# Experts in blocks of two sizes: 82 of 384 choices and 16 of 128, in place of 92 of 384

**Trace summary.** How to read it: one execution, slowest core, us unless ns; L and a number is a source line. 1 busy time by engine, 2 the same in 40 slices (tenths; PEclk the granted TensorE clock), 3 DMA queues, 4 the chain that set the end, 5 groups by cost and what they waited for, 6 DMA issues and landing times.

```text
span 1550.5 us, 30886 instructions
## 1 busy us (share of the span) xinstructions
PE 1455.9 (94%) x9278; PEld 1411.6 (91%) x9278; DVE 1102.9 (71%) x3112; ACT 963.1 (62%) x2133; POOL 1137.6 (73%) x907
## 2 busy tenths in 40 slices
PE   5899999899991599999999999999999999999996
PEld 5799898799981599999999999999999999999996
DVE  3589999789887476767666666666666667676764
ACT  1578888678771366666666666656565656565663
POOL 2127777677776388878888888878888888887885
PEclk9899999999995699999999999999999999999998
DMA  1356886344533244454544444445444445444443
GB/s 41 117 142 127 147 146 132 79 92 92 96 77 66 65 94 105 94 105 95 105 96 103 101 97 105 94 99 101 106 91 107 93 106 96 104 95 104 94 104 49
DMA packets 171975, 153.64 MB, mean 99 GB/s; under 512 B 56498, under 2 KB 148529, under 8 KB 171810
## 3 DMA queue, kind: packets, MB, share of 16 engines
q0 software_dynamic: 60160, 63.58, 25.9%
q1 hardware_dynamic: 111650, 88.08, 22.1%
HBM read 56.90 MB, written 58.49 MB: 74 GB/s over the span
## 4 chain that ended last, share of the span: by engine, by line
PE 66%; issue 0%; DMA 0%; POOL 0%; SPq 0%; DVE 0%; ACT 0%; POOLq 0%
PE ps_hid L1421 31%; PE ps_y L1432 21%; PE ps_y L1434 9%; PE ps_xT L1406 4%; POOL out L1320 0%; DMA xrow<-normalized_tokens,tab 0%; DMA tab<-slot_table 0%; SPq L1289 0%; SPq L1286 0%; DVE xmain_lo L1364 0%; SPq L1294 0%; ACT xmain_hi L1329 0%; DVE xrest_lo L1365 0%; SPq L1284 0%; DVE yrow L1393 0%
## 5 line engine op out<-in xcount | busy, mean ns | idle before, releaser
L1320 POOL DMA_INDIRECT out<-yrow,tab x276 | 438.2, 1588 | 124.2 <-issue 106.8
L1432 PE MATMUL ps_y<-wout,hid_hi 128*128 128x384 f32 x1656 | 483.4, 362 | 0.0
L1308 POOL DMA_INDIRECT xrow<-normalized_tokens,tab x276 | 385.1, 1395 | 100.8 <-issue 73.2
L1385 DVE SCALAR_TENSOR_TENSOR hid_lo<-ps_hid,hid_hi 128x384 fp32r<-128x384 f32 x552 | 307.7, 557 | 197.6 <-ACT hid_hi L1350 197.6
L1434 PE MATMUL ps_y<-wout,hid_lo 128*128 128x192 f32 x1656 | 414.6, 250 | 0.0
L1350 ACT ACTIVATE hid_hi<-ps_hid 128x384 fp32r<-128x384 f32 x552 | 271.3, 491 | 221.9 <-PE ps_hid L1421 221.8
L1434 PEld LDWEIGHTS ps_y<-wout,hid_lo 128*128 128x128 f32 x1656 | 316.4, 191 | 0.0
L1432 PEld LDWEIGHTS ps_y<-wout,hid_hi 128*128 128x128 f32 x1656 | 311.0, 188 | 0.0
L1033 POOL DMA_INDIRECT slot_table<-entry,idx x224 | 224.4, 1002 | 68.8 <-issue 65.9
L1358 ACT ACTIVATE yrow<-ps_y,tab 128x192 f32<-128x192 f32 x276 | 116.3, 421 | 160.4 <-PE ps_y L1434 159.0
L1421 PE MATMUL ps_hid<-xmain_hi,wmain_hi 128*128 128x384 f32 x552 | 187.7, 340 | 2.1 <-DVE xrest_lo L1365 2.1
(11 more groups left out here) (285 smaller groups left out, 2703.4 us busy)
## 6 DMA issues: line engine op xcount, KB each, us to landing
wrest<-wi_rest_all SPq DMA_DIRECT2D x92, 384.0 KB, 3.0
out<-h SPq DMA_DIRECT2D x64, 192.0 KB, 4.6
normalized_tokens<-xn SPq DMA_DIRECT2D x64, 192.0 KB
p<-in_x SPq DMA_DIRECT2D x127, 64.0 KB
wo_all<-in_L_ffn_wo SPq DMA_DIRECT2D x8, 576.0 KB
xrow<-normalized_tokens,tab POOLq DMA_INDIRECT x276, 3.3
out<-yrow,tab POOLq DMA_INDIRECT x276, 3.6
normalized_tokens<-xn SPq DMA_DIRECT2D x64, 64.0 KB
```

The lines of the kernel that those rows point to most:

```text
L1308: pool.indirect_dma_start(xrow[:, b % 3, j, :], None, xs_dram, bass.IndirectOffsetOnAxis(ap=tab[:, b % 4, j, 0:1].bitcast(I32), axis=0), b ...
L1320: pool.indirect_dma_start(out, bass.IndirectOffsetOnAxis(ap=tab[:, b % 4, j, 0:1].bitcast(I32), axis=0), yrow[:, b % 2, j, :], None, bound ...
L1385: dve.scalar_tensor_tensor(hid[1][:, f, :], ps_h[:, f % 3, 0:TB], 0.0, hid[0][:, f, :].bitcast(F32), ALU.max, ALU.subtract).then_inc(h_lo, 1)
L1432: pe.matmul(ps_y[:, j, 0:2 * D], slots_f[0], wout[:, b % 2, f, :, :].rearrange("p h d -> p (h d)"), start=(f == 0), stop=False)
```

**Old kernel.**

| what | value |
|---|---|
| time before, median of 3 runs | 1552.02 us (1550.24 to 1552.66) |
| the profiled execution | 1552.16 us, span 1550.5 us |
| busy: PE, DVE, ACT, POOL | 94%, 71%, 62%, 73% |
| chain that ended last, hidden-layer matmuls L1421 | 31% |
| the same, output matmuls L1432 and L1434 | 21% and 9% |
| first hidden tile of the expert stage done, by the timeline | about 527 us after the start |

**Computes.**

```python
B, T, D, F = (8, 256, 192, 768)   # shapes of the expert weights: D=192, F=768, 8 experts, top 2
logits = jnp.einsum('gsd,de->gse', xg.astype(jnp.float32), w_router.astype(jnp.float32))
probs = jax.nn.softmax(logits, axis=-1)
gate, idx = jax.lax.top_k(probs, TOP_K)
...
prio_se = prio.max(axis=2)                 # place of a token in its expert's queue, per group
dispatch = jax.nn.one_hot(prio_se, C, dtype=x.dtype)   # C = 318 places for a group and expert
combine = dispatch * gate_se[..., None].astype(x.dtype)
expert_in = jnp.einsum('gsec,gsd->egcd', dispatch, xg)
h = jax.nn.relu(jnp.einsum('egcd,edf->egcf', expert_in, wi))
expert_out = jnp.einsum('egcf,efd->egcd', h, wo)
out = jnp.einsum('gsec,egcd->gsd', combine, expert_out)
```

**Modification.** The remainders of the experts (up to 127 choices past a multiple of 128 each) are counted in sub-blocks of 128. There are at most 262 of them in all. 82 blocks take three sub-blocks each, 16 blocks take one each, and the small ones come last. Every block still converts the full weights of its expert. The slot table is read through six buffers in place of four, and the list is computed with one block to a partition, so each operation works on 8 experts by 128 partitions, in place of one partition with 92 x 8 elements.

```diff
@@ -34,7 +34,11 @@
 PER_EXPERT = -(-G * C // TB)
 ECAP = PER_EXPERT * TB
 BLOCKS_ALL = E * PER_EXPERT + 1
-NB = (2 * G * S + E * (TB - 1)) // TB
+SUBS = (2 * G * S + E * 127) // 128
+NBIG = (SUBS - E * (J - 1)) // J
+NSMALL = max(SUBS - J * NBIG, E * (J - 1))
+NB = NBIG + NSMALL
+NTAB = 6
 FT = F // 128
 DW = 256
 SCALE = float(D) ** -0.5
...
@@ -1203,29 +1221,44 @@
 
         n = [0]
 
-        def step(ins):
+        def step(ins, go_on=False):
             n[0] += 1
             ins.then_inc(self.list_steps, 1)
-            dve.wait_ge(self.list_steps, n[0])
+            if not go_on:
+                dve.wait_ge(self.list_steps, n[0])
 
         dve.wait_ge(self.route, G * STEPS)
-        step(dve.tensor_tensor(self.more[:], self.spread(self.base[0:1, :], PER_EXPERT), self.thr[:], ALU.is_gt))
-        step(dve.tensor_reduce(self.cum[0][:, 8:16], self.more[:], AX.X, ALU.add))
-        for i, d in enumerate((1, 2, 4)):
-            src, dst = self.cum[i % 2], self.cum[1 - i % 2]
-            step(dve.tensor_tensor(dst[:, 8:16], src[:, 8:16], src[:, 8 - d:16 - d], ALU.add))
-        ends = self.cum[1][:, 8:16].unsqueeze(1).to_broadcast([1, NB, E])
-        step(dve.tensor_tensor(self.ge[:], self.spread(self.num[:], E), ends, ALU.is_ge))
-        step(dve.tensor_reduce(self.eb[:], self.ge[:], AX.X, ALU.add))
-        step(dve.tensor_tensor(self.ge_ends[:], self.ge[:], ends, ALU.mult))
-        step(dve.tensor_reduce(self.cb[:], self.ge_ends[:], AX.X, ALU.max))
-        step(dve.tensor_tensor(self.cb[:], self.num[:], self.cb[:], ALU.subtract))
-        step(dve.tensor_scalar(self.cb[:], self.cb[:], float(TB), None, ALU.mult))
-        step(dve.scalar_tensor_tensor(self.cb[:], self.eb[:], float(ECAP), self.cb[:], ALU.mult, ALU.add))
-        step(dve.tensor_scalar(self.out_lists.row[:], self.cb[:], float(E * ECAP), None, ALU.min))
+        step(dve.tensor_scalar(self.is_big[:], self.num[:], float(NBIG), None, ALU.is_lt), True)
+        step(dve.tensor_tensor(self.more[:], self.spread(self.base[:], J * PER_EXPERT), self.thr[:], ALU.is_gt))
+        step(dve.tensor_scalar(self.size[:], self.is_big[:], float(TB - 128), 128.0, ALU.mult, ALU.add), True)
+        step(dve.tensor_scalar(self.skip[:], self.is_big[:], -float(TB), float(TB), ALU.mult, ALU.add), True)
+        step(dve.tensor_scalar(self.numb[:], self.is_big[:], float(NBIG), -float(NBIG), ALU.mult, ALU.add), True)
+        step(dve.tensor_reduce(self.big[0][:, 8:16], self.more[:, :, J - 1::J], AX.X, ALU.add), True)
+        step(dve.tensor_reduce(self.subs[:], self.more[:], AX.X, ALU.add))
+        step(dve.tensor_tensor(self.numb[:], self.numb[:], self.num[:], ALU.add))
+        for src, dst, d in ((0, 1, 1), (1, 2, 2), (2, 1, 4)):
+            step(dve.tensor_tensor(self.big[dst][:, 8:16], self.big[src][:, 8:16], self.big[src][:, 8 - d:16 - d], ALU.add))
+        step(dve.tensor_scalar(self.left[:], self.big[1][:, 7:15], -1.0, float(NBIG), ALU.mult, ALU.add))
+        step(dve.scalar_tensor_tensor(self.used[:], self.left[:], 0.0, self.big[0][:, 8:16], ALU.max, ALU.min))
+        step(dve.scalar_tensor_tensor(self.small[0][:, 8:16], self.used[:], -float(J), self.subs[:], ALU.mult, ALU.add))
+        for src, dst, d in ((0, 1, 1), (1, 2, 2), (2, 1, 4)):
+            step(dve.tensor_tensor(self.small[dst][:, 8:16], self.small[src][:, 8:16], self.small[src][:, 8 - d:16 - d],
+                                   ALU.add))
+        step(dve.tensor_tensor(self.cum[:], self.big[1][:], self.small[1][:], ALU.subtract), True)
+        step(dve.scalar_tensor_tensor(self.rows[:], self.used[:], self.skip[:], self.rows[:], ALU.mult, ALU.add))
+        step(dve.scalar_tensor_tensor(self.cum[:], self.cum[:], self.is_big[:], self.small[1][:], ALU.mult, ALU.add))
+        step(dve.tensor_scalar(self.past[:], self.cum[:, 8:16], self.numb[:], None, ALU.is_le), True)
+        step(dve.scalar_tensor_tensor(self.offs[:], self.cum[:, 7:15], self.size[:], self.rows[:], ALU.mult, ALU.subtract))
+        step(dve.tensor_reduce(self.eb[:], self.past[:], AX.X, ALU.add))
+        step(dve.tensor_scalar(self.past[:], self.names[:], self.eb[:], None, ALU.is_equal), True)
+        step(dve.tensor_scalar(self.spill[:], self.eb[:], float(E), float(E * ECAP), ALU.is_ge, ALU.mult))
+        step(dve.tensor_tensor(self.offs[:], self.offs[:], self.past[:], ALU.mult), True)
         step(dve.tensor_scalar(self.eb[:], self.eb[:], float(E - 1), None, ALU.min))
+        step(dve.tensor_reduce(self.at[:], self.offs[:], AX.X, ALU.add))
+        step(dve.scalar_tensor_tensor(self.at[:], self.numb[:], self.size[:], self.at[:], ALU.mult, ALU.subtract))
         dve.tensor_scalar(self.out_lists.wi_at[:], self.eb[:], float(F), None, ALU.mult)
-        dve.tensor_scalar(self.out_lists.wo_at[:], self.eb[:], float(FT * D), None, ALU.mult).then_inc(self.lists_ready, 1)
+        dve.tensor_scalar(self.out_lists.wo_at[:], self.eb[:], float(FT * D), None, ALU.mult)
+        dve.tensor_tensor(self.out_lists.row[:], self.at[:], self.spill[:], ALU.max).then_inc(self.lists_ready, 1)
         dve.wait_ge(self.lists_ready, 1)
...
+    def parts(b):
+        return J if b < NBIG else 1
+    def before(b):
+        return sum(parts(i) for i in range(max(b, 0)))
...
-    tab = sb("tab", [128, 4, J, 2])
+    tab = sb("tab", [128, NTAB, J, 2])
...
         for b in range(NB):
-            row = sp.value_load(lists.row[0:1, b:b + 1], min_val=0, max_val=E * ECAP)
+            row = sp.value_load(lists.row[b:b + 1, 0:1], min_val=0, max_val=E * ECAP)
             if b >= 4:
                 rest(b - 2)
-                sp.wait_ge(added, 48 * (b - 3))
-                sp.wait_ge(y_ready, b - 3)
+            if b >= NTAB:
+                sp.wait_ge(added, 16 * before(b - NTAB + 1))
+                sp.wait_ge(y_ready, b - NTAB + 1)
...
             pool.wait_ge(y_ready, b + 1)
-            wait(pool, added, 48 * b)
-            for j in range(J):
+            wait(pool, added, 16 * before(b))
+            for j in range(parts(b)):
...
-                act.activation(hid[0][:, f, :], ps_h[:, f % 3, 0:TB], ACT.Relu).then_inc(h_hi, 1)
+                act.activation(hid[0][:, f, 0:slots], ps_h[:, f % 3, 0:slots], ACT.Relu).then_inc(h_hi, 1)
...
-                    ins = pe.matmul(ps_h[:, f % 3, 0:TB], ww, xx[:], start=(n == 0), stop=(n == len(terms) - 1))
+                    ins = pe.matmul(ps_h[:, f % 3, slots], ww, xx[:, slots], start=(n == 0), stop=(n == len(terms) - 1))
...
-            for j in range(J):
+            for j in range(parts(b)):
```

More of the change, by code:

```diff
@@ L860, in sb @@
             return ctx.enter_context(nc.sbuf_tensor(name, shape, dt))
-        self.row = sb("block_row", [1, NB], I32)
-        self.wi_at = sb("block_wi_at", [1, NB], I32)
-        self.wo_at = sb("block_wo_at", [1, NB], I32)
+        self.row = sb("block_row", [128, 1], I32)
+        self.wi_at = sb("block_wi_at", [128, 1], I32)
+        self.wo_at = sb("block_wo_at", [128, 1], I32)
 class Router:
@@ L932, in __init__ @@
         self.basei = sb("basei", [128, E], I32)
[L933 to L942, removed]
+        self.thr_i = sb("thresholds_i", [128, E, J * PER_EXPERT], I32)
+        self.thr = sb("thresholds", [128, E, J * PER_EXPERT])
+        self.num_i = sb("numbers_i", [128, 1], I32)
+        self.num = sb("numbers", [128, 1])
+        self.names = sb("expert_numbers", [128, E])
+        self.rows = sb("first_rows", [128, E])
+        self.more = sb("more", [128, E, J * PER_EXPERT])
+        self.subs = sb("subblocks", [128, E])
+        self.big = [sb(f"big_{i}", [128, 16]) for i in range(3)]
+        self.small = [sb(f"small_{i}", [128, 16]) for i in range(3)]
+        self.cum = sb("cum", [128, 16])
+        self.is_big = sb("is_big", [128, 1])
+        self.size = sb("block_size", [128, 1])
+        self.skip = sb("skip", [128, 1])
+        self.numb = sb("numbers_of_kind", [128, 1])
+        self.left = sb("big_left", [128, E])
+        self.used = sb("big_used", [128, E])
+        self.past = sb("experts_past", [128, E])
+        self.offs = sb("offsets", [128, E])
+        self.eb = sb("eb", [128, 1])
+        self.spill = sb("spill", [128, 1])
+        self.at = sb("at", [128, 1])
         self.consts = sem("route_consts_set")
@@ L979, in constants @@
         mark(pool.iota(self.basei[:], pattern=[[ECAP, E]], base=0, channel_multiplier=0))
-        mark(pool.iota(self.thr_i[:].rearrange("p e i -> p (e i)"), pattern=[[ECAP, E], [TB, PER_EXPERT]], base=0,
+        mark(pool.iota(self.thr_i[:].rearrange("p e i -> p (e i)"), pattern=[[ECAP, E], [128, J * PER_EXPERT]], base=0,
                        channel_multiplier=0))
-        mark(pool.iota(self.num_i[:], pattern=[[1, NB]], base=0, channel_multiplier=0))
+        mark(pool.iota(self.num_i[:], pattern=[[0, 1]], base=0, channel_multiplier=1))
         for s in [self.mask] + self.scan:
@@ L985, in constants @@
         mark(ins)
-        for s in self.cum:
+        for s in self.big + self.small:
```

(82 more changed lines are left out.)

**Estimate beforehand.** TensorE was taken to bound the large blocks and VectorE the small ones. 1552 - 110 (ten large blocks) + 94 (sixteen small) + 2 (change of size) - 3 (end) = 1535 us, 8 times in 10 between 1523 and 1555.

**Effect.** About level: a run takes 0.18% less time than it did.

| | before | after |
|---|---|---|
| median of 20 runs, us | 1551.89 (1550.24 to 1555.36) | 1548.13 (1545.78 to 1559.09) |
| ratio to before, 95% interval | | 0.9982 (0.9975 to 0.9989) |
| span of the profiled execution, us | 1550.5 | 1546.8 |
| first hidden matmul of the expert stage, us | 524.29 | 525.16 |
| from it to the first hidden matmul of block 82 (counted from 0), us | 904.6 | 901.8 |

The kernel became 3.8 us faster, a quarter of a per cent, where 17 us were forecast. Lengths of blocks are taken from the start of a block's first hidden matmul to that of the next block's. The first two fences answer to the earlier trace rows: costliest groups (count | busy, mean ns | idle before, releaser), and stretches (length, busy of PE, PEld, DVE, ACT and POOL, PEclk, DMA share, GB/s).

What follows compares the result with a forecast made beforehand.

Steps and rivals of the forecast that it cites:

- What removing ten large blocks gives: Expert stage: ten blocks of 384, all on the path at 11.0 us each, go away: minus 110 us.
- What sets a small block: Sixteen blocks of 128: VectorE, not TensorE, sets each at 5.9 us, including its wait for ScalarE: plus 94 us.
- TensorE's part as a third of a large block: Small blocks: TensorE's part shrinks to a third of 11.0, about 3.7 us, if columns alone set it.
- The clock, named as the way to the slower side: Small blocks: granted clock falls to 0.50, a block takes about 8 us, kernel ends at 1569 us; chance of slower 0.16.
- The list and the table buffers as nothing: Block list counted as unchanged, deeper slot table as nothing, since TensorE does not wait for it now.
- The change of size and the end: GpSimd's backlog at the change of size may cost 2 us; one last scatter in place of three: minus 3 us.

**Why the prediction was wrong.**

The forecast was 1535 us, as 1552 - 110 + 94 + 2 - 3. The measured time is 1548.1.

**What removing ten large blocks gives: right.** It was put at 110 us, ten of 11.0 us on TensorE. The traces have 11.007 us for one before and 10.980 after.

**What sets a small block: this step failed, and it is the main cause, together with the next.** The prediction put it at 5.9 us, 94 us for sixteen. It rightly said that the conversions of the weights don't shrink with the block and that TensorE would not be the limit. But it added up VectorE's busy time (5.0 us), one wait of 0.6 us and a little for the banks. A small block took 6.87 us at full clock, with VectorE busy only 38.3 of 56 us: 16 x 0.97 = 15.5 us, more than the whole miss of 13.1. It is limited by the order in which its work stands on ScalarE and VectorE. ScalarE makes the high part of the next block's hidden weights (0.85 us) only after the sixth hidden tile, VectorE waits 1.0 us for it and makes the low part (0.92), and only then comes the next x and the next hidden tile; with the hidden matmuls (3.6) and 0.76 us of hand-overs and address reads that is the block.

In a block of 384 the same work is hidden behind output matmuls of 5.1 us (18 pairs of 0.285); in a small block they take 1.7. With the conversions of both weights left out of 15 of the 16 small blocks, a block took 5.5 us and the kernel 1525.9 us: they cost 22 us of it. With the hidden layer's alone left out the block still took 6.67 us and the kernel 1544.0, since the output layer's conversions stand in a second round, from the fourth hidden tile of one block to that of the next through the three banks, nearly as long (0.6 us of it are reads and gaps on ScalarE that stayed in this kernel). So the hidden layer's are not the cause alone; the output layer's alone were not left out. With just ScalarE's hidden-weight part moved ahead of the hidden tiles, where it stood idle, the block took 6.25 us, so 0.6 us of a small block is the place of that one step.

**TensorE's part as a third of a large block: wrong, 3.7 us against 5.5.** The condition that it named, that columns alone set it, does not hold. A hidden matmul of 128 columns took 0.111 us, not 0.058; one of 256 took 0.120, one of 384 takes 0.174. So there is a floor near 0.111 us, and it could have been read before: the pair of output matmuls with 384 and 192 columns takes 0.285 us, that is 0.174 and again 0.111. It lengthened the hidden matmuls of a block from the 1.74 us of a third to 3.4, and they stand in both rounds, all 30 in the first and the last 15 in the second. With 256 columns they took 0.24 us longer in all, and the block 0.23. At a third of a large block's length the first round would be 1.7 us shorter and the second 0.8, so the block would take about 6.1 us, an estimate from these rows: of the 0.97 us the floor is the larger part. It also means that perfectly hidden conversions would have left 16 x 5.5 = 88 us, close to the 94 that the prediction had for other reasons.

**The clock, named as the way to the slower side: there, but small in this kernel.** It was feared for all small blocks; the trace has two blocks at 7.69 and 8.50 us with a granted clock of 0.65 to 0.86 around them, 2.5 us in all. The other 19 executions had a lower mean clock (0.958 to 0.969) than the profiled one (0.974), so it may have cost them more. It mattered more where the block was made shorter: with ScalarE's part moved, the clock stood at 0.50 in four stretches, and of the 9 us that 6.25 us a block should give 1.8 were left (1546.3 us). With hidden matmuls of 256 columns beside it the clock held at 1.00, and the kernel took 1544.6 us. The page "TensorE: Matmul & The Clock Gate" of the Trainium skill, section "What's actually happening", knows two states of TensorE's clock, 1.2 and 2.4 GHz. The traces agree: the granted clock is at 0.50 (from 1466 to 1470 us in the changed kernel) or at 1.00, and values between are of stretches with both.

**The list and the table buffers as nothing: nearly.** VectorE spends 6.1 us on the list in place of 6.5. But with both in place and all blocks of 384, the kernel took 1550.0 us, and a block 0.027 us less, half of the measured gain of 3.8 us. That this is from the table buffers, through the time at which SyncE fetches a block's third part of the hidden weights, is only argued.

**The change of size and the end: too pessimistic by 3 to 4 us.** A backlog of GpSimd's adds at the first small block was put at 2 us and the shorter end at 3 less, -1 us together. The backlog cost nothing that shows: the first small block came 0.4 us early, with four transposes fewer, and took 6.75 us. The end became 4.5 us shorter: from the last block's start it is 13.9 us in place of 22.5, 7.0 in place of 11.5 beyond the block itself. What is left over of the miss, 13.1 - 15.5 for the small blocks - 2.5 for the clock + 2.2 for the shorter large blocks = -2.7 us, lies there, less the 0.9 us by which the expert stage began later.

**What to carry to other kernels.**

Cutting a padded tile into smaller ones saves only what scales with the tile; list what each tile pays whole (here the split of its weights, on two engines) and lay it along the engines in program order, since what a large tile hid behind TensorE's work may stand bare in a small one. A sum of busy times is a lower bound of the round, not the round: follow one small block from its first matmul to the next one's, through every engine's work in program order and every wait, and look for a second round behind the first. Before counting a narrower matmul by its columns, look in the trace for the narrowest one at full rate and take its distance as a floor.

**What the runs showed of the hardware.**

- A matmul with its own weight load of 128 x 128 (f32 data in the reduced format) starts 0.111 us after the one before at 128 columns, 0.120 at 256 and 0.174 at 384, at a granted clock of 1.00 (0.111 at 192 by a difference); 0.213 us at 128 columns and 0.50.
- In the changed kernel TensorE was busy 0.80 of the time (11.23 of 14 us) ahead of a fall of the granted clock, and 0.80 (44.66 of 56 us) in a stretch that stayed at 1.00. With one conversion moved it was 0.88 (17.68 of 20 us) ahead of a fall, and with matmuls of 256 columns besides 0.87 (81.37 of 94 us) without one.
- 82 blocks with the same work ran 0.25% faster (10.980 us in place of 11.007) in a kernel whose transfers of tables and third weight parts were issued at other times; that the times did it was not tried alone.
